# Two-layer graph network: three accumulation banks in the joined edge pipeline, rows turned by unit-matrix products

**Trace summary.** The page is one execution under the profiler, slowest core; times in us unless marked ns, Lnnn a source line. Parts: engine busy times, 40 slices in busy tenths (PEclk is TensorE's granted clock), DMA queues, the critical chain, the costliest instruction groups (busy, mean ns, idle before and its releaser), DMA issues. The chain is left out here.

```text
span 6146.7 us, 74358 instructions
## 1 busy us (share of the span) xinstructions
PE 4085.0 (66%) x17275; PEld 2641.7 (43%) x17276; DVE 2785.8 (45%) x5075; ACT 1855.6 (30%) x5742; POOL 3192.2 (52%) x3281
## 2 busy tenths in 40 slices
PE   5899999999999999999999997753121121112121
PEld 3666666666666666666666664542000000000000
DVE  7655555555555555555555553773111111111112
ACT  2344444444444444444444443351000000000000
POOL 3544444444444444444444440005777777777777
PEclk9999999999999999999999996776555555555555
DMA  7212222222222221222222220114111111111112
GB/s 108 60 45 47 48 47 46 48 47 46 46 48 48 47 47 44 48 48 47 45 48 48 48 47 10 36 40 63 40 40 40 40 40 40 40 40 40 40 40 58
DMA packets 529471, 283.57 MB, mean 46 GB/s; under 512 B 431547, under 2 KB 449749, under 8 KB 529292
## 3 DMA queue, kind: packets, MB, share of 16 engines
q0 software_dynamic: 104800, 134.17, 11.2%
q1 hardware_dynamic: 399486, 137.71, 9.7%
q10 hardware_dynamic: 25005, 10.02, 0.9%
HBM read 264.71 MB, written 16.05 MB: 46 GB/s over the span
## 5 line engine op out<-in xcount | busy, mean ns | idle before, releaser
L1466 POOL DMA_INDIRECT BR<-g2D,mS x1564 | 1479.4, 946 | 704.4 <-issue 694.2
L709 PE MATMUL PS<-BR,AL 128*128 128x329 f32 x3328 | 1443.9, 517 | 175.8 <-DVE AL L873 92.7
L1493 PE MATMUL PS<-BR,ZR 128*128 x1664 | 389.5, 339 | 1553.0 <-SPq L1443 1514.2
L657 POOL DMA_INDIRECT ZR<-hD,mS x832 | 831.1, 999 | 1069.1 <-PEq L702 813.5
L657 POOL DMA_INDIRECT AL<-hD,mS x832 | 836.3, 1005 | 912.5 <-PEq L702 648.7
L864 DVE SCALAR_TENSOR_TENSOR PS<-PS,a 128x528 f32<-128x528 f32 x832 | 596.2, 717 | 1393.1 <-PE PS L684 1390.3
L683 PE MATMUL PS<-Wz,AL 128*128 128x264 f32 x3328 | 1068.8, 403 | 12.6 <-ACT AL L776 9.7
L684 PE MATMUL PS<-BR,AL 128*128 x3328 | 1029.4, 391 | 0.0
L1508 DVE TENSOR_TENSOR ZR<-PS,ZR 128x512 bf16<-128x512 f32 x416 | 287.0, 691 | 1611.0 <-PE PS L1493 1610.6
L1493 PEld LDWEIGHTS PS<-BR,ZR 128*128 128x128 bf16 x1664 | 173.2, 104 | 1769.2 <-SPq L1443 1561.6
L683 PEld LDWEIGHTS PS<-Wz,AL 128*128 128x128 f32 x3328 | 616.9, 194 | 209.0 <-issue 43.6
(11 more groups left out here) (292 smaller groups left out, 3517.9 us busy)
## 6 DMA issues: line engine op xcount, KB each, us to landing
BR<-relD SPq DMA_DIRECT2D x209, 256.0 KB
ZR<-ea SPq DMA_DIRECT2D x832, 32.0 KB, 1.8
AL<-ea SPq DMA_DIRECT2D x832, 32.0 KB, 1.8
BR<-g2D,mS POOLq DMA_INDIRECT x1564, 2.5
ZR<-hD,mS POOLq DMA_INDIRECT x832, 2.4
AL<-hD,mS POOLq DMA_INDIRECT x832, 2.5
AL<-hD SPq DMA_DIRECT2D x28, 224.0 KB, 2.7
BR<-flagD SPq DMA_DIRECT2D x52, 64.5 KB
```

The costliest lines, as they stand in the source:

```text
L657: Q.indirect_dma_start(Z(j)[:, 0:64], None, hD, bass.IndirectOffsetOnAxis(mS[:, j // 16, j % 16:j % 16 + 1], 0)).then_inc(g1[k], 16)
L709: ins = P.matmul(SUMP[:, ds(bank(j + t), AC)], oh2[:, k % 2, (j + t) % 4, :], R2[:, k % 2, (j + t) % 4, :], start=False, stop=False, skip_ ...
L1466: Q.indirect_dma_start(ring3[:, j * 192:j * 192 + 192], None, g2D, bass.IndirectOffsetOnAxis(mS[:, (j // 16) % 4, j % 16:j % 16 + 1], 0)). ...
L1493: ins = P.matmul(sums, oh3[:, (j // 4) % ONES, j % 4, :], rows, start=False, stop=False, skip_group_check=True)
```

**Timings so far.**

- time, median of 3 runs: 6151.39 us (6147.18 to 6152.04)
- profiled execution, its own time: 6148.04 us
- its span: 6146.7 us
- TensorE (PE) products busy: 4085.0 us, 66%
- VectorE (DVE) busy: 2785.8 us, 45%
- ScalarE (ACT) busy: 1855.6 us, 30%
- GpSimd (POOL) busy: 3192.2 us, 52%

**Task.**

```python
h = relu(layernorm(x))
x_l, x_r = h @ W_l + b_l, h @ W_r + b_r               # 4 heads of 64
m = leaky_relu(x_l[src] + x_r[dst] + edge_attr @ W_e, 0.2)
alpha = einsum('ehf,hf->eh', m, att)                  # self loops are added to the edges
ex = exp(alpha - segment_max(alpha, dst)[dst])
out = segment_sum(x_l[src] * (ex / segment_sum(ex, dst)[dst]), dst)   # per head, then mean over heads
x = x + relu(batchnorm(out + bias))
# second layer: h = relu(layernorm(x)); x = x + segment_mean(h[src], dst) @ w_l.T + h @ w_r.T + b
```

**Patch.** There are three accumulation banks (4, 5 and 6), by the block's number modulo 3. `turn` is no longer a transpose into a bank of its own: it is a product of the rows with the unit matrix, with the start flag set, and it writes to columns 384 to 511 of the two banks that the last tile of the pair of sums before does not use, one pair before the sums of that bank. The one-column products go. `score` of a pair follows one iteration after its `turn`, `sums` stands ahead of `turn`, and addresses are fetched an iteration ahead (`addresses`). ScalarE copies the two turned tiles in two instructions and then the sums. The lag is 27 pairs.

```diff
-LAG = 26
+LAG = 27
@@ tables
-    v(V.tensor_scalar(tI3, tI[:, 1, :], 1, None, ALU.bitwise_and))
...
+    v(V.scalar_tensor_tensor(third, slot, -3.0, bcl, ALU.mult, ALU.add))
+    v(V.tensor_scalar(slot, third, 512.0, 2048.0, ALU.mult, ALU.add))
...
+    for t in range(2):
+        v(V.tensor_scalar(over3, third, 2.0 - t, -3.0, ALU.is_ge, ALU.mult))
+        v(V.tensor_tensor(over3, over3, third, ALU.add))
+        v(V.tensor_scalar(over3, over3, 512.0, 2944.0 + 512.0 * t, ALU.mult, ALU.add))
+        v(V.tensor_copy(tI4[:, t, :], over3))
@@ TensorE
+    def turned_to(table, p, mode):
+        if mode == "first" and p < LAG - 1:
+            return [SUMP[:, o:o + 128] for o in (2432, 2944)]
+        return [SUMP[:, ds(table(2 * (p - LAG + 1) + t), 128)] for t in range(2)]
@@
+            def addresses(p):
+                if active(p, mode, LAG):
+                    at[p] = [ahead(P, SUMP[:, ds(bank(2 * (p - LAG) + t), AC)]) for t in range(2)]
+                if active(p, mode, 0):
+                    to[p] = [ahead(P, ap) for ap in turned_to(turns, p, mode)]
...
             def turn(p):
...
-                    ins = P.transpose(PS[:, 4, (j % 2) * 128:(j % 2) * 128 + 128], Z(j), ident)
+                    ins = P.matmul(to[p][t], Z(j), ident, start=True, stop=True, skip_group_check=True)
                 ins.then_inc(t_rdy.s, 1)
...
-            def forget(j):
-                return P.matmul(SUMP[:, ds(other(j), 1)], nil[:, 0:128], nil[:, 128:129], start=True, stop=True, skip_group_check=True)
...
             def sums(p):
...
-                if p % 16 != 10:
-                    fl.take(P)
-                    forget(j)
+                fl.take(P)
...
                 for t in range(2):
-                    if t == 1:
-                        forget(j + 1)
-                    ins = P.matmul(SUMP[:, ds(bank(j + t), AC)], oh2[:, k % 2, (j + t) % 4, :], R2[:, k % 2, (j + t) % 4, :],
-                                   start=False, stop=False, skip_group_check=True)
-                ins.then_inc(ag.s, 1)
+                    P.matmul(at[p][t], oh2[:, k % 2, (j + t) % 4, :], R2[:, k % 2, (j + t) % 4, :],
+                             start=False, stop=False, skip_group_check=True)
...
             for p in range(steps):
-                main = active(p, mode, 0)
-                if main:
-                    turn(p)
+                scored = active(p, mode, 1)
+                if scored:
+                    zo_rdy.take(P)
                 if active(p, mode, LAG):
                     sums(p)
-                if main:
+                if active(p, mode, 0):
+                    turn(p)
...
+                if scored:
                     free1.take(P)
...
                 if active(p, mode, 16):
                     maxima(p)
-                if main:
-                    score(p, 0)
-                if p % 16 == 9 and active(p + 1, mode, LAG):
-                    fl.take(P)
-                    forget(2 * (p + 1 - LAG)).then_inc(rv.s, 1)
-                if main:
-                    score(p, 1)
+                if scored:
+                    score(p - 1, 0)
+                addresses(p + 1)
+                if scored:
+                    score(p - 1, 1)
@@ ScalarE, per pair
-                    t_rdy.take(A)
-                    A.copy(zo1[:, p % 2, :], PS[:, 4, 0:256]).then_inc(zo_rdy.s, 1)
...
-                ag.take(A)
-                A.copy(to[0], frm[0]).then_inc(aw.s, 1)
...
+                if main:
+                    turned = [ahead(A, ap) for ap in turned_to(turns, p, mode)]
+                if s3:
+                    j = 2 * (p - LAG)
+                    to = [ahead(A, BIG[:, ds(block(j + t) * AC, AC)]) for t in range(2)]
+                    frm = [ahead(A, SUMP[:, ds(bank(j + t), AC)]) for t in range(2)]
+                t_rdy.take(A)
+                if main:
+                    A.copy(zo1[:, p % 2, 0:128], turned[0])
+                    A.copy(zo1[:, p % 2, 128:256], turned[1]).then_inc(zo_rdy.s, 1)
+                if s3:
+                    A.copy(to[0], frm[0]).then_inc(aw.s, 1)
+                    aw.take(A)
+                    A.copy(to[1], frm[1]).then_inc(fl.s, 1)
```

More of the change, by code:

```diff
@@ L88, in build @@
     tabD = dram("tabD", [2, NS], i32)
-    bankD = dram("bankD", [2, NS + 1], i32)
+    bankD = dram("bankD", [3, NS + 1], i32)
     tab3D = dram("tab3D", [3, NS], i32)
@@ L230, in build @@
     tI, tI3, slot = sb("tI", [128, 3, 13], i32), sb("tI3", [128, 13], i32), sm[:, 6, 0:13]
-    tI4, tI5 = sb("tI4", [128, 13], i32), sb("tI5", [1, 1], i32)
+    tI4, tI5 = sb("tI4", [128, 2, 13], i32), sb("tI5", [1, 2], i32)
     v(V.tensor_copy(tI[:, 0, :], cnt))
@@ L257, in build @@
     v(V.tensor_copy(tI[:, 2, :], eoff))
-    v(V.tensor_scalar(tI3, tI[:, 1, :], 1, None, ALU.bitwise_and))
+    third, over3 = sm[:, 4, 0:13], sm[:, 4, 16:29]
+    v(V.tensor_scalar(slot, bcl, 171.0, None, ALU.mult))
+    v(V.tensor_copy(tI3, slot))
+    v(V.tensor_scalar(tI3, tI3, 9, None, ALU.arith_shift_right))
     v(V.tensor_copy(slot, tI3))
-    v(V.tensor_scalar(slot, slot, 512.0, 2560.0, ALU.mult, ALU.add))
+    v(V.scalar_tensor_tensor(third, slot, -3.0, bcl, ALU.mult, ALU.add))
+    v(V.tensor_scalar(slot, third, 512.0, 2048.0, ALU.mult, ALU.add))
     v(V.tensor_copy(tI3, slot))
[L262 to L265, removed]
+    for t in range(2):
[3 more added lines that the diff above has]
+        v(V.tensor_copy(tI4[:, t, :], over3))
+    v(V.memset(over3[0:1, 0:1], 2432.0))
+    v(V.memset(over3[0:1, 1:2], 2944.0))
+    v(V.tensor_copy(tI5, over3[0:1, 0:2]))
     tN, tNf = sb("tN", [128, 13], i32), sm[:, 7, 0:13]
@@ L275, in build @@
         dma(S, bankD[0, 0:NS].rearrange("(k p) -> p k", p=128), tI3, dB)
-        dma(S, bankD[1, 1:NS + 1].rearrange("(k p) -> p k", p=128), tI4, dB)
-        dma(S, bankD[1, 0:1].rearrange("(a b) -> a b", a=1), tI5, dB)
+        for t in range(2):
+            dma(S, bankD[1 + t, 1:NS + 1].rearrange("(k p) -> p k", p=128), tI4[:, t, :], dB)
+            dma(S, bankD[1 + t, 0:1].rearrange("(a b) -> a b", a=1), tI5[:, t:t + 1], dB)
         dma(S, needD[0, 0:NQ1].rearrange("(k p) -> p k", p=32), tN[3:128:4, :], dB)
@@ L374, in build @@
     dma(S, bT, tabD[0:1, :], dB)
-    for t in range(2):
-        dma(S, banks_of[t], bankD[t:t + 1, 0:NS], dB)
+    dma(S, banks_of[0], bankD[0:1, 0:NS], dB)
+    with nc.allow_non_contiguous_dma(reason="each second entry of two small tables"):
+        for t in range(2):
+            dma(S, banks_of[1][:, t:NS:2], bankD[1 + t:2 + t, 0:NS:2], dB)
     z4 = zo.rearrange("p t (u c) -> p (t u) c", c=128)
@@ L541, in build @@
     t_rdy, zo_rdy, oh_rdy, m_rdy, free1, wt_rdy, hc, go, told, zq, zs, mrf = flows("p1_", 12)
-    o2_rdy, hx, x_rdy, px_rdy, ag, fl = flows("p2_", 6)
+    o2_rdy, hx, x_rdy, px_rdy, fl = flows("p2_", 5)
     s2r, s2b, s2f, vv, d_rdy, lm, exA, fx, fr, ot, rv, rs, aw = flows("s2_", 13)
@@ L558, in active, with in_three @@
         return p >= lag if mode == "first" else p < lag if mode == "last" else True
-    def in_three(eng, some):
+    def in_three(eng, some, last):
         some(0, "first", 32)
@@ L564, in in_three @@
             some(i, "all", 32)
-        some(NS // 64, "last", LAG)
+        some(NS // 64, "last", last)
     class Table:
@@ L664, in some @@
             block = Table(P, bT, i, "pb", NB - 1, 64)
-            bank, other = Table(P, banks_of[0], i, "sl", 3072, 64), Table(P, banks_of[1], i, "gt", 3472, 64)
+            bank, turns = Table(P, banks_of[0], i, "sl", 3072, 64), Table(P, banks_of[1], i, "gt", 3456, 64)
+            to, at = {}, {}
+            def addresses(p):
[3 more added lines that the diff above has]
+                    to[p] = [ahead(P, ap) for ap in turned_to(turns, p, mode)]
+                elif p < steps:
+                    to[p] = [ahead(P, SUMP[:, ds(turns(2 * (min(p, LAG - 2) - LAG + 1) + t), 1)]) for t in range(2)]
             def turn(p):
-                for j in (2 * p, 2 * p + 1):
+                for t in range(2):
+                    j = 2 * p + t
                     if j % 4 == 0:
@@ L671, in turn, with forget @@
                         es[(j // 4) % 8].take(P, 64)
-                    ins = P.transpose(PS[:, 4, (j % 2) * 128:(j % 2) * 128 + 128], Z(j), ident)
+                    ins = P.matmul(to[p][t], Z(j), ident, start=True, stop=True, skip_group_check=True)
+                ins.then_inc(t_rdy.s, 1)
+            def forget(p):
+                for t in range(2):
+                    ins = P.matmul(to[p][t], nil[:, 0:128], nil[:, 128:129], start=True, stop=True, skip_group_check=True)
+                    if t == 0 and 1 <= p <= 23:
+                        ins.then_inc(m_rdy.s, 1)
                 ins.then_inc(t_rdy.s, 1)
@@ L677, in score @@
                 xr = ahead(P, BIG[:, ds(block(j) * MC + XO, MC)])
-                if t == 0:
-                    zo_rdy.take(P)
                 if j % 4 == 0:
@@ L686, in score @@
                     ins.then_inc(m_rdy.s, 1)
```

(88 more changed lines are left out.)

**Estimate beforehand.** The prediction took TensorE's steps per pair of tiles and its stops to bound the stage: 135 us more for steps over 832 pairs, less 80 us for stops and clock, about 55 us slower, so 6205 us, range 6040 to 6320.

**Effect.** Faster: a run takes 7.1% less time than it did.

The kernel after takes 5711.55 us (median of 4 runs, 5709.44 to 5715.1) against 6151.72 us for the one before: a ratio of 0.9286, with a 95% interval from 0.9270 to 0.9302. That is 440 us less, where 55 us more had been forecast; it lies outside the range.

The account below looks back on a forecast made before the run.

Parts of the forecast that it names:

- TensorE bounds the stage.: In the change's stage TensorE is the limit, busy nine tenths or more of nearly every slice, other engines about half.
- Taking away the one-column products is worth 0.22 us per pair.: In the sums, two one-column products per pair of tiles go, priced at 0.11 us each: 0.22 us less.
- The unit products cost 0.45 us more per pair, 0.31 at the least.: Two turns as two-pass float32 products take 0.76 us per pair in place of 0.31, priced by the nearest unit-matrix product.
- the lower bound: For the turns, a pass costs no more than a transpose's 0.155 us; with one-column products gone, 0.09 us more per pair.
- Shorter stops and a steadier clock give back 80 us.: At TensorE's address-table register loads, some 215 us of stops: fetching a pair ahead and fewer clock falls return 80 us.
- The strongest way to the other side, at 6010 us.: Early fetch hides nearly all stops, unit products cost a transpose's pass: 6151 + 75 - 215; faster by over 0.2%: chance 0.35.

**Why the prediction was wrong.**

**The main cause.** Each one-column product with zeros cost TensorE 0.30 us, not the 0.11 us from its start to the start of the next sum. There are two in a pair and 832 pairs, so taking them out was worth 0.60 us per pair, some 500 us; the unit-matrix products that now turn the rows cost only 0.22 us more per pair than the transposes. Taking the one-column products out of the kernel before, and nothing else, brought the time from 6149 to 5567 us; putting them back into the kernel after raised it from 5712 to 6092 us.

**Where the 0.30 us lies.** These are the weight loads of the kernel before (TensorE's load queue: start, us, instruction, [idle before]):

```profile
1540.42 0.09 PEld L690 LDWEIGHTS PS<-lmS 1*128 1x128 bf16 x1 [0.17 <-issue]
1540.52 0.30 PEld L709 LDWEIGHTS PS<-BR,AL 128*128 128x128 f32 x2
1541.27 0.09 PEld L690 LDWEIGHTS PS<-lmS 1*128 1x128 bf16 x1 [0.45 <-issue]
1541.38 0.30 PEld L709 LDWEIGHTS PS<-BR,AL 128*128 128x128 f32 x2
```

and those of the kernel after:

```profile
1529.01 0.97 PEld L735 LDWEIGHTS PS<-BR,AL 128*128 128x128 f32 x4
1530.07 0.69 PEld L700 LDWEIGHTS PS<-C,ZR 128*128 128x128 f32 x4
```

After, the loads of a sum begin at 1529.01, 0.22 us ahead of its first pass at 1529.23, under the columns of the scores. Before, the queue stands idle and loads the one-row weights only at 1541.27 us, when the product starts; the sum's weights follow only at 1541.38, when the sum itself starts. So it is 0.09 us ahead of the one-column product (the two turns ahead of the first need 0.22 us for their columns, and it starts 0.31 us after their start), 0.11 us of its own, and 0.10 us by which the sum's first pass is longer (544 ns in place of 438). With weights of 128 rows for the same one-column product, the first 0.09 us vanished and the whole fell to 0.11 us per product; so 0.19 of the 0.30 us belongs to the change between one row and 128 rows of weights. The rest is read as a product too short to load the next weights under: that load began with the product, 0.03 us ahead of the sum.

The Trainium skill, page "TensorE: Matmul & The Clock Gate", section "Step-by-step: what each phase is for", says that weight loads are pulled ahead of running products if their row groups do not conflict or if they go to a background buffer. The loads of 128-row weights here do run ahead of products on 128 rows, as at 1529.01 us; that loads between one row and 128 rows do not is what the runs add. The Trainium skill, same page, section "The mechanism", has loads overlap only when row groups differ; this trace shows otherwise, and the measurement decides.

One column of weights does the same as one row. The small products of the maxima in the kernel after, whose weights have 128 rows and one column, show it at the full clock:

```profile
1548.92 0.38 PE L744 MATMUL PS<-C,BR 128*1 128x128 f32 x2
1549.13 0.38 PE L745 MATMUL PS<-C,BR 128*1 128x128 f32 x2
1549.44 0.71 PE L717 MATMUL PS<-Wz,AL 128*128 128x264 f32 x2
1549.99 0.61 PE L718 MATMUL PS<-BR,AL 128*128 x2
```

Between two of them the step is 0.21 us. From the second to the scores, whose weights have 128 columns, it is 0.31, and the first product of the scores then takes 0.55 us, not 0.445. So in these traces the cost goes with a change of the weights' shape, and not with the single row as such.

**Point by point.**

- *TensorE bounds the stage.* Right: removing 0.38 us of its steps per pair shortened the stage by more than that.
- *Taking away the one-column products is worth 0.22 us per pair.* This step failed, and it turned the sign: the measured worth is 0.60. A start-to-start time prices an instruction only when its neighbours keep their length without it. The trace before held the answer: the two sums and two such products took 1.62 us (1540.42 to 1542.04), while two sums alone, at the scores' rate (0.445 us for two passes of 264 columns, so 0.277 for a pass of 329), take 1.11; the 0.09 us ahead of the first product comes on top.
- *The unit products cost 0.45 us more per pair, 0.31 at the least.* Oversized, the lower bound too: 0.22 us, measured by changing the turns alone (pair of 3.93 against 3.71 us). The row taken for them, 0.38 us at 1518.09, holds two things that the turns do not have. It lies in part at the lower clock (mean granted clock 0.84 from 1518.09 to 1518.47); the same product takes 0.31 us at the full clock. And its weights have one column, so about 0.09 us of that is the change of weights ahead of the scores. What is left is 0.22 us, which is the measured size of a turn. The lower bound took a transpose's 0.155 us per pass; a pass in a run of equal ones is 0.111, for the transposes too: the 0.31 us of the two transposes held the 0.09 us ahead of the one-column product.
- *Shorter stops and a steadier clock give back 80 us.* Right in kind: idle time gave 85 us, and what is neither idle nor in a clean pair, the time lost at the lower clock among it, 39. The 80 had no sum behind it, so its nearness is in part luck. Fetching the addresses in their own iteration cost 49 us of the 85; the rest was not isolated. Nor are all stops register loads, as had been supposed. In 300 to 3100 us before, 218 us were idle, and by the profile 73 of them ended with a VectorE result (L873); in the kernel after no stop ended with its counterpart:

```profile
L709 PE MATMUL PS<-BR,AL 128*128 128x329 f32 x2557 | 1087.4, 508 | 131.9 <-DVE AL L873 73.0 <-issue 38.1 <-ACT BR L780 20.8
```

- *The strongest way to the other side, at 6010 us.* It rested on hidden stops, with the unit products at their lower cost; the cause that ruled was not among the rivals.

Put together per pair: 0.22 for the turns less 0.60 for the one-column products is -0.38 us, or -0.375 by the clean pairs, 312 us over 832 pairs; with 85 us of stops and 39 us of the remainder it is 436 of the 440 us measured. The forecast had +0.16 us per pair and 80 us of stops. Of the 495 us between forecast and result, the one-column products make some 316 (0.38 us per pair too little), the oversized turns some 131, and the stops and the remainder 44.

**The shorter pair does not need the new order.** With the products alone exchanged, two banks and the old order, the pair took the same 3.34 us and the kernel 5671 us, 40 us less than with the whole change; but there the sums, at nearly all block bounds, are not begun anew, and most loads of one address table are gone with the products. How much of the shorter stops needs the new order therefore stays open, but for the 49 us of the early fetch. The third bank and the early turns are what lets the turns' own start flag begin the sums anew.

**What to carry to other kernels.**

A tiny product in a chain of large ones is not priced by its own row: look at the weight-load queue for loads that stand idle until the product, and at the first pass of the product behind for a longer duration than its fellows. The reliable price is the chain with it less the same columns at the rate of an undisturbed run. Before a row is taken as a price, see which clock was granted in it. If a tiny product is needed for a flag or a semaphore, let a product that runs anyway carry it, or at least give it weights of as many rows and columns as its neighbours.

**What the runs showed of the hardware.**

- A float32 product makes two passes of 0.84 to 0.87 ns per column each, from 128 to 329 columns (0.445 us for two passes of 264, 0.445 for four of 128). In the clean pair of the kernel after, where all weights are 128 by 128, the weight loads add nothing to these steps. A turn by a unit-matrix product takes 0.22 us, a transpose in one pass 0.11.
- A one-column product cost 0.30 us with weights of one row and 0.11 us with weights of 128 rows, with the same type and column.
- The granted clock in 300 to 3100 us, the mean of its two levels, rose from 0.97 to 0.99 when only the turns became unit products, though the stage then held more work, and to 0.99 too when only the one-column products went. A stop can be paid twice: in the kernel before, after 1.81 us of idling, the same two passes of a sum took 1.46 us instead of 0.82, at a granted clock of 0.50 from 1514.80 to 1518.21 us. It need not be: an equal stop of 1.81 us ahead of the sum at 464.92 us left that sum at 0.82, as did the 0.95 us ahead of 1550.90.

```profile
1514.81 1.46 PE L709 MATMUL PS<-BR,AL 128*128 128x329 f32 x2 [1.81 <-DVE AL L873]
...
1520.77 0.82 PE L709 MATMUL PS<-BR,AL 128*128 128x329 f32 x2
```
